# Wide output projection in three fp32r products instead of one fp32 product, and two tiles turned ahead of the first queries

**Profiler page.** How to read it: one execution, slowest core, us unless ns; L and a number is a source line. 1 busy time by engine, 2 the same in 40 slices (tenths; PEclk the granted TensorE clock), 3 DMA queues, 4 the chain that set the end, 5 groups by cost and what they waited for, 6 DMA issues and landing times.

```text
span 177.2 us, 3842 instructions; the slowest of 8 cores (174.3 to 177.2 us)
## 1 busy us (share of the span) xinstructions
PE 169.7 (96%) x1274; PEld 151.4 (85%) x1274; DVE 97.7 (55%) x311; ACT 96.0 (54%) x258; POOL 48.9 (28%) x66
## 2 busy tenths in 40 slices
PE   7799999996999999998999999999999999999893
PEld 7778778885888999988799999999999999998792
DVE  1448972356997366326954655667765573460300
ACT  3155997151799563632654664654365555467150
POOL 3201113115202976910203002596700040000300
PEclk9999999999999999999999999999999999999999
DMA  4899999999894399994003799367000694000000
GB/s 122 224 194 297 302 301 246 329 240 261 189 340 183 104 261 339 274 331 144 0 0 106 254 226 287 142 130 216 17 0 0 134 237 167 4 2 0 4 0 30
DMA packets 16196, 29.39 MB, mean 166 GB/s; under 512 B 1456, under 2 KB 7344, under 8 KB 16176
## 3 DMA queue, kind: packets, MB, share of 16 engines
q1 hardware_dynamic: 15888, 28.97, 57.2%
q10 hardware_dynamic: 288, 0.16, 0.3%
HBM read 29.00 MB, written 0.13 MB: 164 GB/s over the span
## 4 chain that ended last, share of the span: by engine, by line
PE 71%; SPq 12%; DMA 10%; DVE 2%; issue 2%; POOL 1%; DVEq 0%
PE bank L934 11%; DMA raw_kv<-in_kv 10%; PE bank L931 10%; PE quad L1130 8%; PE quad L1143 8%; PE bank L1177 8%; PE bank L1165 7%; SPq L286 5%; PE quad L1152 4%; PE quad L1107 4%; PE bank L1115 4%; SPq L291 3%; SPq L296 3%; PE bank L1001 2%; PE quad L986 1%
## 5 line engine op out<-in xcount | busy, mean ns | idle before, releaser
L389 POOL TENSOR_TENSOR kv_l<-raw_kv,kv_h 128x512 fp32r<-128x512 f32 x20 | 26.2, 1314 | 63.6 <-DVE kv_h L697 63.6
L819 DVE TENSOR_REDUCE nm<-quad 128x1 f32<-128x257 f32 x32 | 13.6, 425 | 22.8 <-PE quad L1143 22.5
L589 ACT ACTIVATE pt<-quad 128x256 f32<-128x256 f32 x32 | 12.3, 383 | 21.4 <-PE quad L1152 21.4
L481 ACT ACTIVATE keys<-bank,vec 128x256 f32<-128x256 f32 x32 | 15.0, 470 | 15.6 <-PE bank L931 15.4
L675 DVE TENSOR_TENSOR vals<-bank,v_bias 128x256 f32<-128x256 f32 x32 | 13.4, 418 | 11.6 <-PE bank L934 10.7
L1130 PE MATMUL quad<-hT,raw_q 128*128 128x128 f32 x128 | 19.4, 275 | 0.0
L1143 PE MATMUL quad<-keys,qT 128*128 128x257 f32 x64 | 19.3, 383 | 0.0
L1177 PE MATMUL bank<-raw_o,c 128*128 128x256 f32 x64 | 19.2, 382 | 0.0
L595 ACT ACTIVATE pr<-quad,nm 128x257 f32<-128x257 f32 x32 | 15.1, 472 | 5.9 <-DVE nm L819 5.9
L413 POOL TENSOR_TENSOR v_bias<-raw_vb 128x256 f32<-128x256 f32 x16 | 12.6, 788 | 18.0 <-DMA raw_vb<-in_vb 18.0
L1130 PEld LDWEIGHTS quad<-hT,raw_q 128*128 128x128 f32 x128 | 17.2, 191 | 0.3
(11 more groups left out here) (108 smaller groups left out, 368.3 us busy)
## 6 DMA issues: line engine op xcount, KB each, us to landing
raw_kv<-in_kv SPq DMA_DIRECT2D x16, 512.0 KB, 12.7
raw_vb<-in_vb SPq DMA_DIRECT2D x16, 256.0 KB, 12.4
raw_q<-in_q SPq DMA_DIRECT2D x16, 256.0 KB, 6.4
raw_o<-in_o SPq DMA_DIRECT2D x16, 256.0 KB, 5.4
w_up<-in_w SPq DMA_DIRECT2D x1, 1024.0 KB, 17.1
w_down<-in_w SPq DMA_DIRECT2D x1, 1024.0 KB, 27.1
w_up<-in_wf SPq DMA_DIRECT2D x4, 256.0 KB, 6.3
w_down<-in_wf SPq DMA_DIRECT2D x4, 256.0 KB, 7.5
```

The lines of the kernel that those rows point to most:

```text
L389: pool.tensor_tensor(low, weights, kv_h[:, i % RING_H, :], ALU.subtract).then_inc(kv_lo, 1)
L481: act.activation(unit_keys(u)[:, r, 0:S], fill_bank(p)[:, 0:S], ACT.Identity, bias=col("bk", 2 * u + r), scale=1.0).then_inc(f_key, 1)
L819: dve.tensor_reduce(nm[:, i:i + 1], bank[gl % 2][:, 0:S + 1], AX.X, ALU.max, negate=True).then_inc(s_max, 1)
```

**Starting point.**

- median of 3 runs: 178.63 us (178.26 to 179.21)
- profiled execution: 178.94 us
- span of the slowest core in it: 177.2 us
- TensorE busy: 169.7 us (96%)
- VectorE busy: 97.7 us (55%)
- ScalarE busy: 96.0 us (54%)
- GpSimd busy: 48.9 us (28%)
- granted TensorE clock, mean: 0.999 of full speed

**Computes.**

```python
def _cross_attention(q_in, kv_in, wq, bq, wk, bk, wv, bv, wo, bo, bias_k, bias_v):   # D=256, H=16, K=128
    qh = (q_in @ wq + bq).reshape(b, q_len, H, K)
    kh = (kv_in @ wk + bk).reshape(b, t, H, K)
    vh = (kv_in @ wv + bv).reshape(b, t, H, K)
    kh = jnp.concatenate([kh, jnp.broadcast_to(bias_k, (b, 1, H, K))], axis=1)
    vh = jnp.concatenate([vh, jnp.broadcast_to(bias_v, (b, 1, H, K))], axis=1)
    logits = jnp.einsum('bqhk,bthk->bhqt', qh, kh) / jnp.sqrt(K)
    weights = jax.nn.softmax(logits, axis=-1)
    ctx = jnp.einsum('bhqt,bthk->bqhk', weights, vh).reshape(b, q_len, H * K)
    return ctx @ wo + bo

x = _L0_xattn_ref(x, ctx_2048, ...)                 # narrow self and cross attention, MLP
h = _layer_norm(x, ln1_scale, ln1_offset)
x = x + _cross_attention(h, ctx_2048, ...)          # wide, first half (16 heads)
h = _layer_norm(x, ln2_scale, ln2_offset)
x = x + _cross_attention(h, ctx_2048, ...)          # wide, second half (16 heads)
h = _layer_norm(x, ln_mlp_scale, ln_mlp_offset)
return x + jax.nn.gelu(h @ w_fc1 + b_fc1, approximate=False) @ w_fc2 + b_fc2
```

**Patch.** The wide output product takes a high and a low part of the context (`c_h`, `c_l`) and of the weights (`o_h`, `o_l`), three fp32r products for one fp32 product. ScalarE writes the high part of the context, VectorE the low part; VectorE also makes both parts of the output weights, one unit (two heads) at a time. Ring `o_h` has 3 slots; `kv_h` has 5 instead of 6 (RING_H). The places of the fills are newly drawn (the same 64 key and value fills, and 20 weight splits, at other places). TensorE's wait for a context buffer is now for the low part. At the start, both tiles of rows are normalised and turned before the first queries are made, in banks of their own.

```diff
-RING_H = 6
+RING_H = 5
 FILLS = {
...
-    "DVE": [..., [1, 0, 0, 0, 0, 0, 0, 0, 0, 0, 0, 1, 0, 1, 0, 0, 0, 0, 0, 0, 0, 0, 1, 0, 0, 0, 0, 0,
-        0, 0, 0, 0, 0, 0, 1, 0, 0, 0, 0, 0, 0, 1, 0, 0, 0], [1, 0, 1, 0, 1, 0, 0, 0, 0, 0, 0, 0, 0, 0, 1, 0,
-        0, 0, 0, 0, 0, 1, 0, 0, 0, 0, 0, 0, 0, 1, 0, 0, 1, 0, 0, 0, 0, 0, 0, 0, 0, 0, 0, 0, 0, 1]],
+    "DVE": [..., [1, 0, 0, 1, 0, 0, 1, 1, 0, 0, 0, 0, 0, 0, 0, 0, 0, 0, 0, 0, 0, 1, 0, 1, 0, 1, 0, 0,
+        0, 0, 0, 0, 0, 0, 0, 0, 0, 0, 0, 0, 0, 1, 0, 0, 1], [1, 1, 1, 0, 0, 0, 1, 0, 0, 0, 0, 0, 0, 0, 0, 0,
+        0, 0, 1, 0, 0, 0, 0, 0, 0, 0, 0, 0, 0, 1, 0, 0, 0, 0, 0, 0, 0, 0, 1, 0, 0, 0, 0, 0, 0, 0]],
...
-    "DVE, high": [..., [0, 0, 0, 0, 0, 0, 0, 1, 0, 0, 0, 0, 0, 0, 0, 0, 0, 0, 1, 0, 0, 0, 0, 0, 0, 0, 0, 0,
-        0, 1, 0, 1, 0, 0, 1, 0, 0, 3, 0, 0, 0, 0, 0, 0, 0], [0, 1, 0, 1, 0, 0, 0, 0, 0, 0, 0, 0, 0, 0, 0, 0,
-        0, 0, 0, 0, 0, 0, 0, 1, 0, 0, 0, 0, 0, 0, 0, 0, 0, 0, 0, 0, 0, 0, 0, 0, 0, 0, 0, 0, 0, 0]],
+    "DVE, high": [..., [0, 1, 1, 0, 0, 0, 2, 0, 0, 0, 0, 0, 0, 0, 0, 0, 0, 0, 0, 0, 0, 0, 2, 0, 0, 0, 0, 0,
+        0, 0, 0, 0, 0, 0, 0, 0, 0, 2, 0, 0, 1, 0, 1, 0, 0], [1, 0, 1, 0, 0, 1, 0, 0, 0, 0, 0, 0, 0, 0, 0, 0,
+        0, 0, 0, 0, 0, 0, 0, 0, 0, 0, 0, 0, 0, 0, 0, 0, 0, 0, 0, 0, 0, 0, 0, 0, 0, 0, 0, 0, 0, 0]],
...
-RING_Q, RING_O = 8, 7
+RING_Q, RING_O, RING_OH = 8, 7, 3
...
+        def turned_bank(c, k):
+            return bank[(1, 6)[k] if c == 1 else 3 - k]
...
-                act.activation(c1[:, gl % 3, :], context_bank(gl), ACT.Identity,
+                act.activation(c_h[:, gl % 3, :], context_bank(gl), ACT.Identity,
                                bias=col("bias_v", gl), scale=1.0).then_inc(c_ev, 1)
...
             normalise(0)
+            normalise(1)
             dve.wait_ge(d_vec, 16)
             turned_rows(0)
-            normalise(1)
...
+            def out_high(v):
+                dve.wait_ge(d_o[v % RING_O], 16 * (v // RING_O + 1))
+                if v >= RING_OH:
+                    dve.wait_ge(o_mm, 2 * (v - RING_OH) + 2)
+                dve.tensor_copy(o_h[:, v % RING_OH, :], raw_o[:, v % RING_O, :]).then_inc(o_hi, 1)
+
+            def out_low(v):
+                dve.wait_ge(o_hi, v + 1)
+                dve.tensor_tensor(o_l[:, v % RING_O, :], raw_o[:, v % RING_O, :], o_h[:, v % RING_OH, :],
+                                  ALU.subtract).then_inc(o_lo, 1)
+
+            def context_low(gl):
+                dve.wait_ge(c_ev, gl + 1)
+                dve.scalar_tensor_tensor(c_l[:, gl % 3, :], context_bank(gl), col("bias_v", gl), c_h[:, gl % 3, :], ALU.add,
+                                         ALU.subtract).then_inc(c_lo, 1)
...
+                    if n < H1 and n % 2 == 1:
+                        out_high(gl // 2)
+                    if 2 <= n <= H1 and n % 2 == 0:
+                        out_low(gl // 2 - 1)
+                    if LAG1 + 1 <= n < H1 + LAG1 + 1:
+                        context_low(gl - LAG1 - 1)
...
-            keep_busy(14)
+            keep_busy(10)
             layer_norm(0)
+            layer_norm(1)
+            keep_busy(2)
             rows_turned(0)
             pe.wait_ge(d_wq, 16)
-            queries(0, 0)
-            layer_norm(1)
-            queries(0, 1)
+            for m in range(KD):
+                queries(0, m)
             rows_turned(1)
...
-                    pe.wait_ge(c_ev, gl - 2 if n == H1 - 1 else gl)
+                    pe.wait_ge(c_lo, gl - 2 if n == H1 - 1 else gl)
...
-                if hh == 0:
-                    pe.wait_ge(d_o[v % RING_O], 16 * (v // RING_O + 1))
-                pe.wait_ge(c_ev, gl + 1)
-                pe.matmul(bank[5][:, 0:D], c1[:, gl % 3, :], raw_o[:, v % RING_O, hh * D:(hh + 1) * D],
-                          start=(n == 0), stop=(n == H1 - 1)).then_inc(o_mm, 1)
+                pe.wait_ge(c_lo, gl + 1)
+                pe.wait_ge(o_lo, v + 1)
+                at = slice(hh * D, (hh + 1) * D)
+                high, low = o_h[:, v % RING_OH, at], o_l[:, v % RING_O, at]
+                for i, (c, w) in enumerate(((c_h, high), (c_l, high), (c_h, low))):
+                    last = pe.matmul(bank[5][:, 0:D], c[:, gl % 3, :], w, start=(n == 0 and i == 0),
+                                     stop=(n == H1 - 1 and i == 2))
+                last.then_inc(o_mm, 1)
```

More of the change, by code:

```diff
@@ L64 @@
 FILLS = {
[3 rows of a table removed]
[L68 to L71, removed]
[3 rows of a table removed]
-    "POOL": [[0, 0, 1, 0, 0, 1, 0, 0, 3, 0, 1, 0, 0, 0, 0, 0, 1, 0, 0], [1, 0, 0, 1, 0, 0, 1, 0, 0, 1, 0, 0, 0,
-        0, 1, 0, 0, 0, 0, 0, 0, 0, 0, 0, 0, 0], [0, 0, 0, 0, 0, 1, 0, 0, 0], [1, 0, 0, 1, 0, 0, 0, 1, 0]],
-    "DVE, high": [[0, 0, 0, 0, 0, 0, 0, 0, 0, 0, 0, 0, 0, 0, 0, 0, 0, 1], [1, 0, 0, 0, 0, 0, 0, 0, 0, 0, 0, 0, 1, 1,
[3 rows of a table removed]
-    "POOL, low": [[0, 0, 0, 0, 0, 0, 0, 0, 0, 0, 1, 0, 0, 1, 0, 0, 1, 0, 0], [0, 0, 0, 1, 0, 0, 1, 1, 1, 0, 0, 0, 1,
-        0, 0, 0, 0, 1, 0, 0, 2, 0, 0, 0, 0, 0], [0, 0, 0, 0, 0, 3, 2, 1, 1], [0, 0, 0, 0, 0, 0, 0, 2, 0]],
[3 rows of a table added]
+    "ACT": [[1, 1, 0, 0, 0, 0, 0, 0, 1, 0, 0, 1, 0, 1, 0, 1, 0, 0, 1, 0], [2, 0, 1, 0, 1, 0, 0, 1, 0, 0, 0, 1,
+        0, 0, 0, 1, 0, 1, 0, 0, 2], [0, 2, 1, 0, 1, 0, 0, 1, 0, 0, 0, 1, 0, 0, 0, 0, 0, 1, 0, 0, 1, 0, 2],
+        [2, 0, 0, 0, 1, 0, 0, 0, 0, 1, 0, 0, 0, 0, 1, 0, 0, 0, 0, 0, 0, 0, 0]],
+    "DVE": [[0, 0, 0, 0, 0, 1, 0, 0, 0, 1, 0, 0, 1, 2, 0, 1, 0, 1], [0, 1, 0, 1, 0, 0, 1, 0, 0, 1, 0, 1, 0, 1,
[3 rows of a table added]
+    "POOL": [[0, 0, 0, 2, 0, 0, 0, 0, 2, 0, 1, 0, 1, 0, 0, 0, 0, 0, 0], [1, 0, 1, 0, 0, 0, 0, 0, 0, 0, 0, 0, 0,
+        1, 0, 2, 1, 0, 0, 0, 0, 0, 0, 0, 0, 1], [1, 0, 0, 1, 0, 0, 0, 1, 0], [0, 0, 0, 0, 0, 0, 0, 0, 0]],
+    "DVE, high": [[0, 0, 0, 0, 0, 0, 0, 0, 0, 0, 0, 0, 0, 0, 0, 0, 1, 0], [1, 0, 0, 0, 0, 0, 0, 0, 0, 0, 0, 0, 2, 1,
[3 rows of a table added]
+    "POOL, low": [[0, 0, 0, 0, 0, 0, 0, 0, 0, 0, 1, 0, 0, 2, 0, 0, 0, 0, 0], [0, 0, 1, 0, 0, 1, 0, 0, 0, 0, 0, 0, 2,
+        0, 0, 0, 0, 0, 3, 0, 0, 0, 0, 1, 0, 0], [0, 0, 0, 2, 3, 0, 0, 0, 0], [1, 0, 1, 1, 0, 0, 0, 1, 0]],
 }
@@ L168, in build @@
         pt = [sb(f"pt{i}", [P, KT, P]) for i in range(2)]
-        c1 = sb("c1", [P, 3, P])
-        raw_q, raw_o = sb("raw_q", [P, RING_Q, 2 * D]), sb("raw_o", [P, RING_O, 2 * D])
+        raw_q = sb("raw_q", [P, RING_Q, 2 * D])
+        c_h, c_l = sb("c_h", [P, 3, P], f32r), sb("c_l", [P, 3, P], f32r)
+        o_h = sb("o_h", [P, RING_OH, 2 * D], f32r)
+        stack.append(ExitStack())
+        raw_o = sb("raw_o", [P, RING_O, 2 * D])
+        stack.pop().close()
+        o_l = sb("o_l", [P, RING_O, 2 * D], f32r)
         keys.append(sb("keys1", [P, SLOTS - EARLY_UNITS, 2, SP]))
@@ L209, in build @@
             "q_mm", "q_ev", "s_mm", "s_max", "s_exp", "s_rs", "s_pn"))
-        t_mm, t_ev, pv_mm, c_ev, o_mm = (sem(n) for n in ("t_mm", "t_ev", "pv_mm", "c_ev", "o_mm"))
+        t_mm, t_ev, pv_mm, c_ev, c_lo, o_hi, o_lo, o_mm = (sem(n) for n in (
+            "t_mm", "t_ev", "pv_mm", "c_ev", "c_lo", "o_hi", "o_lo", "o_mm"))
         def col(name, i=0):
@@ L471, in layer_norm @@
                 (scale, i), (shift, j) = LN_SCALE[c], LN_SHIFT[c]
-                act.activation(hT[:, 0, at], bank[3][:, at], ACT.Identity, bias=col(shift, j),
+                act.activation(hT[:, 0, at], turned_bank(c, 0)[:, at], ACT.Identity, bias=col(shift, j),
                                scale=col(scale, i)).then_inc(ln_ev, 1)
@@ L658, in turned_rows @@
                 (scale, i), (shift, j) = LN_SCALE[c], LN_SHIFT[c]
-                dve.tensor_scalar(hT[:, 1, at], bank[2][:, at], col(scale, i + 1), col(shift, j + 1), ALU.mult,
+                dve.tensor_scalar(hT[:, 1, at], turned_bank(c, 1)[:, at], col(scale, i + 1), col(shift, j + 1), ALU.mult,
                                   ALU.add).then_inc(ln_ev2, 1)
@@ L892, in layer_norm @@
                 for k in range(KD):
-                    pe.transpose(bank[3 - k][:, t * P:(t + 1) * P], xn[:, t, k * P:(k + 1) * P], ident).then_inc(ln_mm, 1)
+                    pe.transpose(turned_bank(c, k)[:, t * P:(t + 1) * P], xn[:, t, k * P:(k + 1) * P], ident).then_inc(ln_mm, 1)
             def rows_turned(c):
@@ L1141, in wide_scores @@
                 if gl % H1 < 2 <= gl:
-                    pe.wait_ge(c_ev, gl // H1 * H1)
+                    pe.wait_ge(c_lo, gl // H1 * H1)
                 pe.matmul(bank[gl % 2][:, 0:SP], qT[:, gl % 3, :], unit_keys(u)[:, hh, :], start=True,
```

**After the run.** The kernel now needs 3.4% more time.

The kernel after the change took 192.64 us in the median of four runs (184.01 to 199.96), against 178.55 us before. The ratio is 1.034, 95% interval 1.026 to 1.042: slower. In the two long runs some cores were granted 0.849 of the full TensorE clock in the mean; ratios leave such disturbed executions out, and where cores 0 to 3 are disturbed in every kernel of a comparison, the kernel before too, cores 4 to 7 are compared. Timed again beside the experiments, on another chip, the same kernel took 185.47 us (184.98 to 185.84) against 178.49 us, ratio 1.039 (1.032 to 1.045).

What follows compares the result with a forecast made beforehand. The prediction took TensorE to set the wide attention stage's pace before, and VectorE in many iterations after: 178.6 - 2.2 (TensorE's saving) + 3.5 (VectorE's stretching) = 179.9 us, range 175.8 to 183.5.

Steps and rivals of the forecast that it cites:

- 66.4 of 67.8 us: Wide attention stage, 90 to 160 us before: VectorE's work would rise from 41.99 to 66.4 us, the stretch shrink to 67.8.
- The sum's two terms, -2.2 and +3.5 us: Wide stage: TensorE saves 2.2 us over 32 heads; VectorE setting the pace in many iterations adds about 3.5 us.

**Why the prediction was wrong.**

It had the direction and not the size or the main cause: 179.9 us was forecast, at most 183.5, and the kernel took 184.0 us at the least.

The main cause of the measured slowdown is that the first query weights of the wide stage come late. The changed fill tables put one GpSimd subtraction behind two weight splits. A bias load waits for that subtraction, and the query weights stand behind that load in the in-order queue: issued at 73.86 us instead of 66.27 on one core. On four of eight cores TensorE then waited 1.9 to 2.3 us for them, and on three of the four the granted clock of the whole span was 0.981. On one of these the clock fell to 0.60 and 0.55, mostly the 1.2 GHz level, for the 4 us around and behind a gap of 1.96 us. The cores that waited ended at 180.6 to 183.3 us, the others at 176.7 to 177.4. With only these loads moved ahead, the kernel came 3.2 to 4.2 us nearer to the one before, out of 7 us (the ratio fell from 1.039 to 1.015). Holding the same loads back in the old kernel, and doing nothing else, took it from 181.25 to between 185.5 and 187.7 us. The Trainium skill ("TensorE: Matmul & The Clock Gate", Part 1) has the halved clock as the default state, which activity releases. The trace agrees with the release: the clock was back at 1.00 from 86 us, when TensorE had been busy for the whole 2 us before.

The rest of the slowdown is on every core. The length of the wide stage (from its first query to the last output product) shows it:

| kernel | wide stage, us | fp32r products of fills in it |
|---|---|---|
| before, eight cores | 82.0 | 144 |
| after, the four cores that had the query weights in time | 84.8 to 85.1 | 168 |
| after, the four cores that waited | 85.7 to 88.0 | 168 |
| new tables, old fp32 product, cores 4 to 7 | 84.3 to 84.5 | 168 |
| old tables, new product, eight cores | 90.0 | 144 |

Point by point:

- "The new fill tables also put 13 weight splits and 16 value evictions into the wide stages, where 11 and 14 were: about 1.6 us more." This is the step that failed. The counts are right, but it is all that the sum took for the tables. The tables were read as pieces of VectorE's work. They also decide when a buffer comes free and so when a load goes out, which the sum put at nothing without a reason: 7.6 us of delay for the query weights, 3.2 to 4.2 us of time. And they moved four fills of TensorE's own work into the wide stage, 24 products of 0.12 us or 2.9 us. The stages ahead became only 1.1 us shorter in return: from the first scores of the self attention to the first wide query it was 67.0 to 67.3 us on cores that did not wait, where the shortest before was 68.1. TensorE had waited for nothing on most cores between the first query of the cross attention and the first product of the MLP, and now it stood still there for 1.8 us. Two of these waits, of 0.5 us each for raw and for final contexts, are there with the old product under the new tables too, so they come from the tables. Without the late loads a core is thus 1.7 us slower (2.8 - 1.1), which the times bear out: the cores that did not wait ended at 176.7 to 177.4 us, where the median core before ended at 175.7.
- Of the three fp32r products, on TensorE: "Three of them take 0.36 us, so a head saves 0.07 us and 32 heads save 2.2 us." This held. A whole head without a fill took 1.90 us where it took 1.98, on every core looked at. The three products by themselves take 0.44 us from start to start and the fp32 one 0.43, which looks like no gain, but the four context products in front of them became 0.08 us shorter.
- "I expect VectorE to set the pace in many iterations and stretch them by 0.1 us or a little more each, about 3.5 us in all." The mechanism was right and the size near. Under the new tables, with the query weights' loads moved ahead, the new product made the kernel 0.7 us slower than the old one (178.1 against 177.4 us on four cores), although TensorE's share of it is 2.6 us less. By difference some 3 us went into waits, among them those of TensorE for the low part of a context: 10 of 13 heads without a fill took 1.90 us and three took 2.18 to 2.28. The load was near the forecast too, VectorE busy for 62.2 us from 90 to 160 us where 66.4 of 67.8 us were forecast; the 1.6 us for the tables did not fall into this stretch, which held 9 weight splits and 12 value evictions where it had held 10 and 12. Under the old tables the waits are much longer: with the product alone the kernel took 186.67 us against 178.49, the wide stage 90.0 us on every core, and TensorE's waits for VectorE of which the profile shows the idle time come to 6.9 us on one core (3.3 + 2.1 + 1.5). So the new tables do what VectorE's new work needs, and lose elsewhere more than the product brings.
- "The prologue's new order may give a few tenths; the sum takes nothing for it." Nothing shows: the first scores of the self attention began at 11.4 us on the median core, before and after.

The sum's two terms, -2.2 and +3.5 us, were thus about right for the product alone under the new tables. Most of the measured slowdown comes from what the sum left out, and that it pointed the same way is luck.

What stays open: with the loads moved ahead the kernel is still 1.5% slower than before (0.6 to 2.4%). The 1.7 us on every core are part of it, and late loads at other places are another: one core waited 2.1 us for a fill whose weights GpSimd split late, again behind a subtraction that waited for its bias load. How much of the rest each has was not separated by a run. Giving the subtraction its old place in GpSimd's table was not tried.

**What to carry to other kernels.**

When the place of an instruction in one engine's list changes, follow the buffer that it frees to the load that waits for it, and from there to every load behind that one in the same queue: a subtraction of 0.7 us that no engine waited for delayed the query weights by 7.6 us. When work moves out of a stage, ask what it was covering there: four fills less left 1.8 us of waits bare, and that stretch became 1.1 us shorter and not 2.9. Take the length of a product over a whole iteration that waits for nothing, and not from its own start to the next. A busy share of 99.7% does not exclude waits of 0.2 us in many iterations. And where TensorE is busy all the time, count a new wait of 2 us as more than its length, because the clock after it is at stake: waits of 2.3 to 3.0 us were followed by a wide stage 1.4 us longer (83.4 against 82.1 us), waits of 0.3 to 1.1 us were not.

**What the runs showed of the hardware that was not expected.**

- A change from fp32 to fp32r products costs nothing by itself, though the timeline looks as if it did. The first fp32r product of 128x256 behind fp32 work holds the array for 0.20 us and each one after it for 0.12 us, but the four fp32 products of 128x128 in front of it take 0.36 us instead of 0.45. Three fp32r products in place of one fp32 product of that size saved 0.08 us in a whole head (1.98 to 1.90 us).
- A gap of 1.96 us on a core whose TensorE was otherwise busy was followed by about 4 us at a granted clock near 0.6. In the kernel with its loads held back, gaps of 2.3 to 3.0 us brought the clock to 0.50 on all four cores that had them, and gaps of 0.3 to 1.1 us left it at 1.00. One core of the changed kernel with a wait of 2.3 us kept 1.000 and ended at 180.6 us, where the three whose clock fell ended at 182.5 to 183.3, so such a gap does not always bring it down.
- GpSimd holds VectorE up when both work between SBUF operands: VectorE's rounding of 128x512 took 0.42 us alone and 1.24 us beside a GpSimd subtraction of 1.31 us, its subtraction 0.68 us alone and 1.79 us beside one of 1.35 us. The Trainium skill ("SBUF — State Buffer", Who interferes with whom) calls the port pair that the two share an exclusive lock; these durations, longer by 0.82 and 1.11 us, agree with VectorE waiting for most of what was left of the other's instruction.
